# Masked attention: both key tiles' products in one visit; K of batch 1 in the opening; expert search counted on PE

### What is the reference?

```python
def _L2_xattn_ref(query, key, value, attn_mask, Wq, Wk, Wv, Wo):
    B, S, DIM, H = (4, 512, 256, 16)
    HD = DIM // H
    q = _heads(query @ Wq.T)
    k = _heads(key @ Wk.T)
    v = _heads(value @ Wv.T)
    logits = jnp.einsum('bhqd,bhkd->bhqk', q, k) * SCALE
    masked = jnp.where(mask, logits, -1000000000.0)
    weights = jax.nn.softmax(masked, axis=-1)
    weights = weights * mask.astype(weights.dtype)
    denom = jnp.maximum(weights.sum(axis=-1, keepdims=True), 1e-09)
    weights = weights / denom
    out = jnp.einsum('bhqk,bhkd->bhqd', weights, v)
    ...
    return out @ Wo.T

def _L2_ffn_ref(x, gate_w, ln_w, ln_b, fc1s, b1s, fc2s, b2s):
    xf = x.reshape(-1, d)
    bs = xf.shape[0]
    n = gate_w.shape[0]
    k = int(bs * CAPACITY) // n
    scores = jax.nn.softmax(xf @ gate_w.T, axis=-1)
    vals, idx = jax.lax.top_k(scores.T, k)
    ...
    xf = xf.at[flat_idx].add(out.reshape(k * n, d))
```

### What does the change do?

In the masked layer the products of both key tiles of a unit are made in one visit at the seventh position of each four-head unit (before: one at the fifth, one at the seventh). In both layers K of batch 1 is projected in the opening (all of it in L1, its first half in L2), and the splits, stores and later projections of batch 1 move with it. In the search the comparison writes bf16 in two halves, PE sums both the 16 token tiles and the partitions in 16 accumulating matmuls, and the choice takes one DVE operation less.

```diff
--- before.py
+++ after.py
@@ -887,13 +887,15 @@
         return G * (b - 1) - (1 if masked and b > 1 else 0)
 
     def has_chunk(s, n):
-        return [b for b in range(1, B) if first_group(b) == s - n]
+        return [b for b in range(2, B) if first_group(b) == s - n]
 
     first, script, visits = [], [], {}
     for m in range(DT):
         first += [("k", 0, m, h) for h in range(2)] + [("split", m)]
     first += [("xT", 0, f) for f in range(DT)] + [("q", 0, m) for m in range(DT)] + [("split", 2)]
-    first += [("v", 0, 0, 0), ("v", 0, 0, 1), ("stats",)] + [("max", 0, i) for i in range(NMAX)] + [("negate", 0), ("neg", 0)]
+    first += [("v", 0, 0, 0), ("v", 0, 0, 1), ("stats",)]
+    first += [("k", 1, m, h) for m in range(1 if masked else DT) for h in range(2)]
+    first += [("max", 0, i) for i in range(NMAX)] + [("negate", 0), ("neg", 0)]
     for f in range(NMAX * (SLOTS - 1)):
         s, i = 1 + f // NMAX, f % NMAX
         w = f // 3 if f < 33 else 11 + (f - 33) // 2
@@ -902,6 +904,11 @@
             script += [(w, 0, ("negate", s)), (w + 1, 2, ("neg", s))]
     for b in range(1, B):
         start = UNITS * first_group(b)
+        if b == 1:
+            script += [(start + 2 + h, 2, ("k", b, m, h)) for m in range(1, DT) if masked for h in range(2)]
+            script += [(start + 4 + f, 2, ("xT", b, f)) for f in range(DT)]
+            script += [(start + (13 if masked else 7) + m, 2, ("q", b, m)) for m in range(DT)]
+            continue
         script += [(start + 2 + (11 if masked else 6) * m + h, 2, ("k", b, m, h)) for m in range(DT) for h in range(2)]
         script += [(start + 4 + f, 2, ("xT", b, f)) for f in range(DT)]
         script += [(start + (24 if masked else 11) + m, 2, ("q", b, m)) for m in range(DT)]
@@ -916,7 +923,7 @@
         script.append((UNITS * (s + 1) + (7 if s < SLOTS - 1 else 4), 2, ("invert", s)))
         for u in range(4):
             for kk in range(2):
-                visits[UNITS * s + 4 * u + 5 + 2 * kk] = (s, u, 1 - kk if masked else kk)
+                visits.setdefault(UNITS * s + 4 * u + (7 if masked else 5 + 2 * kk), []).append((s, u, 1 - kk if masked else kk))
     script = sorted(script, key=lambda e: e[:2])
     only_dve = ("split", "stats", "negate", "invert")
     ring = [j for j in first + [e[2] for e in script] if j[0] not in only_dve]
@@ -1087,17 +1094,17 @@
                     sp.dma_start(bo[:], t["L1_xattn_bo"].rearrange("(a n) -> a n", a=1).broadcast_to([P, D])).then_inc(bout_in, 16)
                 for dst, src in wo_loads:
                     sp.dma_start(dst, src).then_inc(wo_in, 16)
+                if not masked:
+                    store(3)
                 negated(0)
                 for s in range(2, G):
                     stack_keys(s)
                     stack_queries(s)
+                store(3 if masked else 4)
                 for s in range(SLOTS - 1 if masked else 0):
                     g = s % G
                     for b in has_chunk(s, 2):
                         store(3 * b + 2)
-                    if s == 2:
-                        stack_keys(G)
-                        stack_queries(G)
                     if g != 1 and s and s + G - 1 < SLOTS:
                         stack_keys(s + G - 1)
                         stack_queries(s + G - 1)
@@ -1107,7 +1114,9 @@
                     for n in range(2):
                         for b in has_chunk(s, n):
                             store(3 * b + n)
-                    if g == 1 and s > 1 and s + G - 1 < SLOTS:
+                        if s == n:
+                            store(4 + n)
+                    if g == 1 and s + G - 1 < SLOTS:
                         stack_keys(s + G - 1)
                         stack_queries(s + G - 1)
                     negated(s + 1)
@@ -1117,11 +1126,12 @@
                         stack_keys(s + G - 1)
                         stack_queries(s + G - 1)
                     if g == 1 and b + 1 < B:
-                        store(3 * (b + 1) + 1)
+                        if b:
+                            store(3 * (b + 1) + 1)
                         store(3 * (b + 1) + 2)
                     if s:
                         take_sums(s - 1)
-                    if g == 0 and b + 1 < B:
+                    if g == 0 and b and b + 1 < B:
                         store(3 * (b + 1))
                     if g == 1 and b + 1 < B:
                         stack_keys(s + G - 1)
@@ -1186,12 +1196,23 @@
                     pool.tensor_tensor(e, e, keeps[:, u, None, :].broadcast_to([P, 2, S]), ALU.mult).then_inc(kept_s, 1)
 
                 rows(1)
+                for chunk in range(3, 4 if masked else 5):
+                    split(pool, chunk, chain)
                 if masked:
                     pool.wait_ge(mk_s, 2 + KT)
                 for s in range(SLOTS if masked else 0):
                     for u in range(4):
                         keep(s, u, 0)
                         keep(s, u, 1)
+                        if s == 0:
+                            if u == 0:
+                                split_high(pool, 4, chain)
+                            if u == 1:
+                                split_low(pool, 4, chain)
+                            if u == 3:
+                                split_high(pool, 5, chain)
+                        if s == 1 and u == 0:
+                            split_low(pool, 5, chain)
                         for b in has_chunk(s, 0):
                             if u == 0:
                                 split_high(pool, 3 * b, chain)
@@ -1338,8 +1359,8 @@
                         scores_of(w)
                     for j in now[:1]:
                         fill(j)
-                    if w in visits:
-                        products(*visits[w])
+                    for visit in visits.get(w, ()):
+                        products(*visit)
                     for j in now[1:]:
                         fill(j)
 
@@ -2043,6 +2064,7 @@
     LO, HI = 32, KEEP // 32
     FEW = 4
     CHUNKS = NT // FEW
+    HALF = NT // 2
     NONE = 2.0 * KEEP
     logits = PS[:, 4, 0:NT * E].rearrange("p (t e) -> p t e", t=NT)
     counted = PS[:, 5, 0:J * E]
@@ -2058,8 +2080,9 @@
         one_r = sb(c, pre + "one_r", [P, NT]); nmr = sb(c, pre + "nmr", [P, NT])
         gate = sb(c, pre + "gate", [P, NT, E]); lm = sb(c, pre + "lm", [P, NT]); ls = sb(c, pre + "ls", [P, NT])
         thr = sb(c, pre + "thr", [P, E], I32); cand = sb(c, pre + "cand", [P, J, E], I32); bits = sb(c, pre + "bits", [P, J, E], I32)
-        ok = sb(c, pre + "ok", [P, J, E]); cnt = sb(c, pre + "cnt", [P, J, E])
-        ge = sb(c, pre + "ge", [P, J, NT, E])
+        ok = sb(c, pre + "ok", [P, J, E]); onesb = sb(c, pre + "onesb", [P, P], BF16)
+        fb_t = sb(c, pre + "fb", [P, 2, FEW * E, HI, 2])
+        ge = fb_t[:, :, :, :, :].rearrange("p h c b f -> p (h c b f)").bitcast(BF16)[:, 0:J * NT * E].rearrange("p (j t e) -> p j t e", j=J, t=NT)
         at = sb(c, pre + "at", [P, 2, NT, E]); scan = [sb(c, pre + "scan%d" % n, [P, 2, 8 + NT, E]) for n in range(2)]
         cntA = sb(c, pre + "cntA", [P, E]); low = sb(c, pre + "low", [P, P])
         slot = sb(c, pre + "slot", [P, NT, E]); hit = sb(c, pre + "hit", [P, NT, E]); gsel = at[:, 0, :, :]
@@ -2071,14 +2094,13 @@
         res = sb(c, pre + "res", [P, 2 * HI * 2])
 
         hot_l = rows[:, :, :, :].rearrange("p h k d -> p h (k d)").rearrange("p h (c e n) -> p h c e n", c=FEW, e=E)
-        fb = ge[:, :, :, :].rearrange("p j t e -> p (j t e)").rearrange("p (h n f) -> p h n f", h=2, f=2).rearrange(
-            "p h (c b) f -> p h c b f", b=HI)
+        fb = fb_t[:, :, :, :, :]
         (w_in, ch_s, mv_s, std_s, std2_s, var2_s, rows_s, sums_s, lgt_s, pool_s, lg_s, le_s, cnt_s, sum_s, rw_s, rwc_s, sh_s, at_s,
-         pre_s, hoth_s, hotl_s, fb_s, part_s, res_s, out_s, gs_s, gt_s, gte_s, top_s) = (sem(pre + n) for n in (
+         pre_s, hoth_s, hotl_s, fb_s, part_s, res_s, out_s, gs_s, gt_s, gte_s, top_s, onesb_s) = (sem(pre + n) for n in (
             "router_in", "dve_chain", "var_ready", "std_ready", "std2_ready", "var2_ready", "rows_ready", "sums_ready",
             "logits_made", "constants_made", "logits_shifted", "exp_ready", "count_ready", "count_summed", "router_summed",
             "router_centred", "shifts_ready", "above_ready", "prefixes_made", "high_marked", "low_marked", "fields_placed",
-            "parts_listed", "list_copied", "list_spread", "gates_chosen", "gate_turned", "gate_copied", "constants_cast"))
+            "parts_listed", "list_copied", "list_spread", "gates_chosen", "gate_turned", "gate_copied", "constants_cast", "ones_cast"))
         A = Flow([PS[:, n, :] for n in range(4)], sem(pre + "r_act_full"), sem(pre + "r_act_free"))
         with nc.Block() as block:
             @block.sync
@@ -2102,6 +2124,7 @@
 
                 pool.iota(bits[:].rearrange("p j e -> p (j e)"), [[1, J * E]], base=0, channel_multiplier=0).then_inc(pool_s, 1)
```

(21 more changed lines are left out.)

### What does the profiler show before the change?

How to read it: one execution, slowest core, us unless ns; L and a number is a source line. 1 busy time by engine, 2 the same in 40 slices (tenths; PEclk the granted TensorE clock), 3 DMA queues, 4 the chain that set the end, 5 groups by cost and what they waited for, 6 DMA issues and landing times. The chain is left out here.

```text
span 3111.4 us, 42687 instructions
## 1 busy us (share of the span) xinstructions
PE 2747.0 (88%) x14733; PEld 1646.2 (53%) x14780; DVE 1538.8 (49%) x3826; ACT 1143.3 (37%) x2197; POOL 1151.5 (37%) x860
## 2 busy tenths in 40 slices
PE   8999868999997799968899999629799999969997
PEld 5555432333333799932333333318655655659997
DVE  4222367878882211167688888261365555441111
ACT  1122322645555233203344455422154445323322
POOL 2000013122101333324677766323266565623332
PEclk9999987999997899978999999759799999979998
DMA  3000024333411799942423240342300000039996
GB/s 120 0 1 1 8 54 77 63 75 53 71 22 53 248 329 324 293 115 42 71 51 53 52 64 7 115 171 33 100 5 1 5 1 1 1 120 332 320 319 210
DMA packets 226226, 309.41 MB, mean 99 GB/s; under 512 B 33060, under 2 KB 176444, under 8 KB 226012
## 3 DMA queue, kind: packets, MB, share of 16 engines
q1 hardware_dynamic: 205516, 273.12, 31.0%
q0 software_dynamic: 20496, 33.57, 4.7%
HBM read 259.10 MB, written 46.66 MB: 98 GB/s over the span
## 5 line engine op out<-in xcount | busy, mean ns | idle before, releaser
L1442 DVE CUSTOM_DVE_ANT_0 PS<-PS,L2a_biasq 128x512 f32<-128x512 f32 x512 | 344.3, 716 | 71.0 <-PE PS L1241 64.3
L1365 ACT ACTIVATE L2a_ex<-PS 128x1024 f32<-128x1024 f32 x256 | 260.8, 1023 | 276.9 <-PE PS L1297 214.3
L1186 POOL TENSOR_TENSOR L2a_ex<-L2a_ex,L2a_keeps 128x1024 int32<-128x1024 int32 x128 | 300.3, 2353 | 165.8 <-ACT L2a_ex L1365 164.2
L1445 DVE TENSOR_REDUCE L1a_mx<-PS 128x1 f32<-128x512 f32 x512 | 326.0, 683 | 55.1 <-PE PS L1241 51.9
L3253 POOL TENSOR_SCALAR L3a_sm<-L3a_sm,L3a_rs 128x128 f32<-128x128 f32 (+3 forms) x256 | 273.7, 1090 | 192.4 <-DVE L3a_rs L3496 192.3
L1365 ACT ACTIVATE L1a_ex<-PS 128x1024 f32<-128x1024 f32 x256 | 254.4, 1023 | 236.9 <-PE PS L1294 236.0
L1241 PE MATMUL PS<-L2a_kst,L2a_qst 96*128 96x512 bf16 x512 | 189.2, 405 | 25.1 <-DVE L2a_mx L1442 19.3
L1241 PE MATMUL PS<-L1a_kst,L1a_qst 96*128 96x512 bf16 x512 | 185.7, 399 | 13.8 <-DMA L1a_qst<-L1a_q_parts 12.4
L1977 ACT ACTIVATE L1f_hT<-PS,L1f_b 128x128 f32<-128x128 f32 x312 | 89.0, 368 | 218.4 <-PE PS L1935 218.4
L1294 PE MATMUL PS<-L2a_qst,L2a_kst 99*128 99x512 bf16 x512 | 158.3, 391 | 4.3 <-DMA L2a_qst<-L2a_nT 4.2
L1977 ACT ACTIVATE L3f_hT<-PS,L3f_b 128x128 f32<-128x128 f32 x312 | 89.0, 368 | 191.3 <-PE PS L1935 191.3
(11 more groups left out here) (582 smaller groups left out, 4999.0 us busy)
## 6 DMA issues: line engine op xcount, KB each, us to landing
L1f_w<-in_L_ffn_w_dram SPq DMA_DIRECT2D x78, 1024.0 KB, 7.7
L3f_w<-in_L_ffn_expert_w_dram SPq DMA_DIRECT2D x78, 1024.0 KB, 8.0
L1a_kst<-L1a_k_parts SPq DMA_DIRECT2D x96, 128.0 KB, 4.5
L2a_kst<-L2a_k_parts SPq DMA_DIRECT2D x96, 128.0 KB, 4.4
L2f_w<-in_L_ffn_fc1s_dram SPq DMA_DIRECT2D x8, 1024.0 KB
L2f_w<-in_L_ffn_fc2s_dram SPq DMA_DIRECT2D x8, 1024.0 KB
L1a_k_parts<-L1a_parts SPq DMA_DIRECT2D x8, 768.0 KB, 3.5
L1a_qst<-L1a_q_parts SPq DMA_DIRECT2D x96, 64.0 KB, 5.2
```

The costliest lines, as they stand in the source:

```text
L1186: pool.tensor_tensor(e, e, keeps[:, u, None, :].broadcast_to([P, 2, S]), ALU.mult).then_inc(kept_s, 1)
L1365: act.activation(ex[:, n % NE, :], scores[w % 2], ACT.Exp, scale=scale).then_inc(s_exp, 1)
L1442: ins = dve.tensor_tensor_reduce(o, o, biasq[:, q, half * 512:(half + 1) * 512], 1.0, -3e38, ALU.add, ALU.max, mx[:, q, h, half:half + 1])
L1445: ins = dve.reduce_max(mx[:, q, h, half:half + 1], o, AX.X)
```

### How fast was the old version?

| | |
|---|---|
| median of 3 runs | 3114.84 us (3105.96 to 3115.15) |
| profiled execution, time | 3113.09 us |
| its span | 3111.4 us, mean granted TensorE clock 0.926 |
| PE busy | 2747.0 us (88%) |
| DVE busy | 1538.8 us (49%) |
| ACT busy | 1143.3 us (37%) |
| GpSimd busy | 1151.5 us (37%) |
| L1 attention, from its first maxima to its last slots | about 470 to 970 us |
| L2 attention, from its first maxima to its last slots | about 1387 to 1975 us |
| search of the L2 router | about 2015 to 2067 us |

### What did the forecast say?

The prediction took PE as the limit in the masked attention and the search as a serial chain; 10 (visits) + 4 (L1) + 2 (L2) + 16 (search) = 32 us off 3114.8 gave 3083 us, range 3058 to 3104.

### Did it help?

Faster: a run takes 0.54% less time than it did.

The kernel took 3095.14 us, median of 4 runs (3093.02 to 3101.43), against 3114.99 us before in the same job (3105.96 to 3115.41). The ratio is 0.9946, with a 95% interval of 0.9923 to 0.9969: faster by 0.54%, 20 us. The forecast was 3083 us with a range of 3058 to 3104.

A forecast was written before the change was run, and what follows sets the result against it.

The forecast's parts named there:

- 16 from the rest: Outside the search: 10 us from merged visits in the masked attention, 4 from early K in L1, 2 in L2.
- The search's term: In the search's serial chain, dropping the reduction and one small operation nets 1.6 us a step, 16 us over ten steps.
- the way to a slower kernel: Long product block starves DVE, its small operations fall under GpSimd's masking, weight loads hide search gain: about 3127 us; slower 0.03.
- the visit's 10: Masked attention: merging two visits saves up to 0.24 us for each of 64 pairs, 15 us; 10 taken, DVE may run dry.
- PE's tail: In each search step, sixteen bf16 products at 0.1 to 0.13 us each, partly hidden, lengthen PE's tail by about 0.7 us.
- the weight loads: At the search's end only the weights gate, landing about when it ends; in the slower case they hide its gain.
- the net of 4: L1: four fills moved into PE's idle time save 7.5 us, against about 3 us of SyncE waiting for GpSimd's split.
- For L2 it had 2 us: L2: two fills moved save 3.8 us, against 1.4 us of DVE emptying ahead of its maxima; net 2 us.

### Why the sign and the range of the forecast held, and its parts did not

**Main cause.** The measured gain of 20 us (3114.99 to 3095.14 us) is that of the search. With the new search alone the kernel took 3092.3 us against 3110.5, a gain of 18 us. The other two parts (the products of both key tiles in one visit, and K of batch 1 projected early) added nothing that can be measured: with the search and the early K, visits apart, it took 3093.4 us, and with all three 3095.1 (ratios 0.9941, 0.9946 and 0.9946). By the traces the early K gave some 3 us in L1 and 9.5 in one slot of L2, and the masked attention with its opening still took 10 us more than before, where small DVE operations, which negate the row maxima, waited for GpSimd's masking. Holding one masking operation of each slot until DVE had negated the maxima took the whole change to 3061.1 us, 34 us less (31 by the ratios to the kernel before in each job). By the traces its masked slots fell by 44 us: 19 of them in four slots in which these operations had waited in the kernel before as well, and 25 in the others, in most of which they waited only after the change. Holding the masking with the new search alone was not run.

**Luck in the sum.** The forecast had 32 us, 16 from the search and 16 from the rest; 20 were measured, of which the search alone gave 18. The search's term alone puts the time inside the range, which was wide enough for all the other terms to be lost; that the total came out near is not a sign that they were right. The time named for the way to a slower kernel, 3127 us, does not follow from its own terms either: 32 us added and the search's 16 lost give 3131 us with the other terms kept and 3141 without the visit's 10.

**The search: right, too small by the trace.** The forecast took 1.6 us off each of ten steps (its terms give 1.5), 16 us in all. By the trace a step went from 5.21 to 2.88 us, 23 us in all; timed alone it gave 18 (the ratio's interval allows 13 to 23). The term that was mis-sized is PE's tail: the 16 bf16 products that replace the reduction were put at 0.1 to 0.13 us each, so that PE would take 0.7 us longer behind the comparison. They took 1.21 us together, 0.076 each, and from the end of the comparison to the choice there were 0.77 us, as between reduction and choice before. That the weight loads do not end the routing held: the steps saved reached the end, and the rest of the program behind the search took 1043.7 us after and 1044.7 before.

**The merged visit: right on PE's time, wrong that it comes off the end.** The forecast had a pair of visits at 1.88 us instead of 2.12 and, with PE as the limit, 10 us off the end. The pair took 1.92 us. But nothing came off: with the visits apart the kernel took 3093.4 us, merged 3095.1, with equal ratios. Two things stood against it. First, with no visit between two pairs of exponentials, GpSimd's masking came later against DVE's negation, and a DVE operation of 0.17 us that had started 0.06 us ahead of the masking now started 0.10 us behind it and took 2.29 us; the undisturbed slots went from 29.6 to 31.6 us. Second, with the masking held the late slots take 29.6 us with visits merged or apart, though PE is booked 0.3 us less in them when merged. DVE, three banks deep, stood idle for 5.4 us of such a slot instead of 4.1, up to 1.42 at a time. That DVE would run dry was the forecast's reason for taking 10 us and not 15; here nothing is left of the saving. That the idle of DVE is what takes it is a reading of these rows, not shown by a run. In the earlier slots the merged visit was some 6 us ahead once the masking was held (521.1 against 527.3 us for all slots of L2), which the times do not confirm.

**The danger named was the real one, but it fell differently.** The forecast named small DVE operations under GpSimd's masking, 2 us in each of 16 slots, as the way to a slower kernel. These operations took 31.5 us in all before and 54.8 after, against 14.3 without a wait, and the late slots lost 2.0 us each. The weight loads, the other half of that way, hid nothing. The step missed is that the kernel before already had such waits in 5 of its 16 slots, up to 5.6 us for operations of 0.9, so the largest gain in sight was not in the change: with the masking held the kernel took 3061.1 us. With the masking held and the early K left out it took 3070.9 us, and its masked attention was 21 us shorter than with the search alone, 19 of them in four slots in which the kernel before had waited as well.

**The early K of batch 1.** For L1 the forecast had 7.5 us off the slots, 3 lost as SyncE waits for a split, net 4. The trace has 8.8 us off the slots (471.1 to 462.3) and 3.1 us more ahead of the first scores, but some of that is spread: two other kernels with the old L1 took 468.7 and 468.8 us for its slots. Over all eight traces L1 with its opening took 507.9 to 510.4 us without the early K and 504.7 to 506.9 with it, 3.3 us less in the mean: the net of 4 was right. For L2 it had 2 us. Here the step failed twice. It did not see that in slot 2 SyncE issued two stackings, 24 transfers, ahead of the sums that DVE waited for; DVE stood 14.4 us and PE 13.6. With the early K one stacking is left ahead of the sums, issued before the slot begins, the sums went out 0.6 us into it instead of 14.4, and the slot fell from 46.7 to 37.2 us. Moving one of the two stackings behind the sums in the kernel before, and nothing else, took it to 39.4 us and the kernel to 0.998 of its time (0.997 to 0.999), so the order of SyncE's transfers is shown as that slot's cause. Nor did it see that the moved splits would meet the negation: with the search in both, the early K raised the negations from 31.5 to 43.2 us, slot 0 from 50.7 to 57.3 and slot 1 from 32.8 to 35.4, and what slot 2 gave was gone (3092.3 us without, 3093.4 with the early K). With the masking held, the kernel took 3061.1 us with the early K and, in another job, 3070.9 without it; by the ratios that is 5 us, with intervals that overlap, and the traces put 14.4 of the 15 us between their L2 slots into slot 2.

**Still open.** Whether the early K and the merged visit are worth a few us each in the time was not settled: stretches that no edit touched vary by as much. Nor can the times exclude that the merged visit costs what the traces have, 7.6 us of L2 with its opening (615.7 merged, 608.1 apart). Ahead of the search the kernel after was 3.3 us slower than before; the other kernels had 2.0 to 3.4 us there too, also the one with the old search (40.0 against 38.0), so it is not put down to the search.

### What carries over to other kernels?

Before moving work between positions of a tuned loop, list the small DVE operations with two SBUF operands on the critical chain and the GpSimd operations around them, with their distance in the trace: a margin of 0.06 us was worth 2 us a slot. A semaphore wait that puts the long GpSimd operation behind the short DVE one made GpSimd wait 9.6 us in all, at most 0.7 at a time, and took more off the end than any of the three parts of the change. And where one engine issues all transfers in order, a 0.5 us transfer that somebody waits for belongs ahead of twelve that nobody needs yet.

### What did the runs show of the hardware that was not expected?

- A DVE operation of 128x16 elements takes 0.17 us alone and up to 2.3 us when GpSimd's masking of 128x1024 starts ahead of it; the profile books the wait as busy time of DVE, with no idle before it.
- Four f32 products of 512 columns in four column groups of 32 take 1.06 us, eight in one visit 1.92 us, so the second four cost 0.86 us.
- 16 accumulating bf16 products of 128x64 with a weight load each took 1.21 us at a granted clock of 0.50 (1.2 GHz), in a stretch where PE did little else.
- A wait of PE can cost more than its length: in slot 3 of the masked attention PE stood 5.0 us and its mean granted clock was 0.92; with the masking held it stood 2.4 us at 1.00, and the slot fell by 4.8 us (42.0 to 37.3), PE's busy time by 2.2 of them. Not every wait does so: in slots 10 and 11 of the kernel after PE stood 2.5 us each and the clock stayed at 1.00.
